# Four graph layers on eight graphs: row maxima as a 1025th score column, and a newly computed order

**Trace summary.** One profiled execution on the slowest core, in us unless ns is written; L12 is line 12 of the kernel. 1 busy time (PEld: TensorE's weight loads), 2 busy tenths in 40 slices (PEclk: granted clock), 3 DMA queues, 4 the chain that ended last, 5 costly groups with the idle time before them and its releaser, 6 DMA issues.

```text
span 1245.6 us, 22912 instructions
## 1 busy us (share of the span) xinstructions
PE 1136.1 (91%) x7796; PEld 1013.0 (81%) x7796; DVE 955.7 (77%) x2509; ACT 831.6 (67%) x1236; POOL 489.0 (39%) x251
## 2 busy tenths in 40 slices
PE   4789999889998999899989879999998999989997
PEld 3678888877887889797888779887798788878987
DVE  4994687786777888867877878897579688577887
ACT  2465675855857678585755757885566767456887
POOL 4530012990018920389101794496001694011000
PEclk9799999999999999999989888999999999999999
DMA  9000210003000310004000130010030010000001
GB/s 310 31 1 1 84 53 1 19 18 135 2 1 1 103 67 2 1 2 169 1 2 1 38 133 1 2 35 1 1 136 1 1 35 2 1 1 1 2 2 34
DMA packets 30225, 44.53 MB, mean 36 GB/s; under 512 B 3361, under 2 KB 21921, under 8 KB 30113
## 3 DMA queue, kind: packets, MB, share of 16 engines
q1 hardware_dynamic: 27696, 42.48, 9.6%
q10 hardware_dynamic: 2416, 0.59, 0.2%
HBM read 38.87 MB, written 4.19 MB: 35 GB/s over the span
## 4 chain that ended last, share of the span: by engine, by line
PE 71%; DVE 14%; issue 7%; ACT 6%; SPq 1%; DMA 1%; DVEq 0%; POOL 0%; ACTq 0%
PE psum L665 24%; PE psum L682 14%; PE psum L538 10%; PE psum L543 7%; PE psum L545 6%; PE psum L544 6%; PE psum L615 3%; DVE scores L958 3%; ACT turned L781 1%; DVE gru_r L1032 1%; ACT scores L775 1%; DVE stats L885 1%; ACT h_nat L739 1%; PE psum L623 1%; SPq L1132 1%
## 5 line engine op out<-in xcount | busy, mean ns | idle before, releaser
L665 PE MATMUL psum<-vals,turned 128*128 128x129 f32 x3072 | 424.2, 285 | 16.9 <-ACT turned L781 10.9
L665 PEld LDWEIGHTS psum<-vals,turned 128*128 128x128 f32 x3072 | 384.6, 196 | 29.3 <-ACT turned L781 8.4
L958 DVE CUSTOM_DVE_ANT_0 scores<-psum,mask 128x1024 f32<-128x1024 f32 x192 | 234.1, 1220 | 51.3 <-PE psum L538 33.2
L775 ACT ACTIVATE scores<-scores,shift_by 128x1024 f32<-128x1024 f32 x192 | 219.3, 1148 | 25.4 <-DVE shift_by L968 14.3
L1089 POOL TENSOR_SCALAR mask<-adj_in 128x1024 bf16<-128x1024 int32 x53 | 196.7, 3711 | 70.6 <-DVE top L958 63.9
L781 ACT ACTIVATE turned<-psum 128x512 f32<-128x512 f32 x309 | 174.9, 593 | 65.2 <-PE psum L538 63.8
L1081 POOL TENSOR_SCALAR rstd<-mean_var 128x4 f32<-128x4 f32 x64 | 14.0, 218 | 518.4 <-DVE mean_var L891 500.0
L538 PE MATMUL psum<-ident_r,scores_r 128*128 128x128 f32 x1536 | 183.4, 258 | 20.9 <-ACT scores L775 14.2
L1094 POOL TENSOR_SCALAR edges<-adj_in 128x1024 fp32r<-128x1024 int32 x52 | 194.0, 3745 | 8.0 <-DVE mask L872 7.1
L768 ACT ACTIVATE scores<-scores,s_col 128x1024 f32<-128x1024 f32 x128 | 146.4, 1149 | 56.6 <-DVE top L958 53.0
L538 PEld LDWEIGHTS psum<-ident_r,scores_r 128*128 128x128 f32 x1536 | 155.6, 143 | 28.2 <-ACT scores L775 11.1
(11 more groups left out here) (141 smaller groups left out, 1952.0 us busy)
## 6 DMA issues: line engine op xcount, KB each, us to landing
adj_in<-in_adj SPq DMA_DIRECT2D x32, 1024.0 KB, 9.0
xs<-in_x SPq DMA_DIRECT2D x16, 256.0 KB, 3.1
out_x<-h_nat SPq DMA_DIRECT2D x16, 256.0 KB, 2.4
raw_w_hh<-in_L_gnn_w_hh SPq DMA_DIRECT2D x1, 192.0 KB, 9.2
raw_weight<-in_L_gnn_weight SPq DMA_DIRECT2D x1, 192.0 KB, 9.5
raw_w_ih<-in_L_gnn_w_ih ACTq DMA_DIRECT2D x1, 192.0 KB, 9.6
raw_W<-in_L_gnn_W ACTq DMA_DIRECT2D x2, 64.0 KB, 6.1
w_vals<-in_L_gnn_W ACTq DMA_DIRECT2D x2, 64.0 KB, 9.3
```

What stands on the lines that cost most here:

```text
L665: m = pe.matmul(acc(k, L, t), tile_of(turned_of(k, L, t), i), vals[k][:, i, 0:VW], start=t % 2 == 0 and i == 0, stop=i == T - 1, skip_grou ...
L775: act.activation(p, p, ACT.Exp, bias=shift_by[k][:, t:t + 1]).then_inc(*signal("probs", k, L, t))
L958: dve.tensor_tensor_reduce(scores_of(k, L, t), logit.rearrange("p b n -> p (b n)"), mask[k][:, t, :], 1.0, LOWEST, ALU.add, ALU.max, top[k ...
```

**Timings so far.**

| | before |
|---|---|
| median of three runs | 1245.71 us (1242.72 to 1246.55) |
| profiled execution: its time, its span | 1248.28 us, 1245.6 us |
| mean granted TensorE clock | 0.966 of full speed |
| busy: TensorE, VectorE, ScalarE, GpSimd | 91%, 77%, 67%, 39% |
| the chain that ended last, by engine | TensorE 71%, VectorE 14%, "issue" 7%, ScalarE 6% |
| TensorE busy in the first 31 us | 13.85 us |

**Computes.**

```python
h = relu(layernorm(x)); x = x + L0(h, adj)   # and so on for L1, L2, L3
# L0 (att0): e = leaky_relu(Ax^T + Ay + (h W a12)(h W)^T, 0.2); e = where(adj > 0, e, -9e15)
#            elu(h W_1 + softmax(e) @ h @ W_2)
# L1 (gru):  3 times: aggr = A^T @ (h @ weight[i]); h = gru_cell(aggr, h)
# L2 (att2): e = Wh a1 + (Wh a2)^T, masked, no leaky_relu; elu(softmax(e) @ Wh)
# L3 (att3): Wh = h W_w^T + W_b; e = leaky_relu(Wh1 + Wh2^T, 0.2), masked; elu(softmax(e) @ Wh)
```

**Patch.** The score tiles get eight more columns, and the row maximum is written to column 1024 of its tile. In att0 and att3 ScalarE takes the leaky slope over 1025 columns, waits for that, and writes the negated 1025th column as the exponential's bias; VectorE's `less` is left there only in att2, as one operation, with the negated first logit part (`s1_minus`) made once for each graph. Some prices of the scheduler, its price for VectorE and all the leads are new, the setup has a lead of its own, and the scheduler is told that `vals` of a layer comes after the last reading of the same buffer by an earlier one.

```diff
@@
     GRU_LAYERS = p1["weight"].shape[0]
     VW = D + 1
     CW = D + 2
+    SW = N + 8
     CHUNK = 2
     CHUNKS = T // CHUNK
     SLOTS = range(2)
@@
 
         SCORES = 3
         at = (nc.sbuf_base + 31) // 32 * 32
-        sb("scores_place", [P, SCORES * N + 8])
-        scores = nc.alloc_sbuf_tensor_at("scores", [P, SCORES, N], F32, offset=at)
-        scores_r = nc.alloc_sbuf_tensor_at("scores_r", [P, SCORES, N], F32R, offset=at)
+        sb("scores_place", [P, SCORES * SW + 8])
+        scores = nc.alloc_sbuf_tensor_at("scores", [P, SCORES, SW], F32, offset=at)
+        scores_r = nc.alloc_sbuf_tensor_at("scores_r", [P, SCORES, SW], F32R, offset=at)
         gru_hn_at = (nc.sbuf_base + 31) // 32 * 32
         sb("gru_hn_place", [P, 2 * N + 8])
         gru_hn = [nc.alloc_sbuf_tensor_at(f"gru_hn{k}", [P, N], F32, offset=gru_hn_at + 4 * N * k) for k in SLOTS] * PAIRS
@@
         shift = [sb(f"shift{k}", [P, T]) for k in SLOTS] * PAIRS
         minus_half = sb("minus_half", [P, T])
         s1_col = [sb(f"s1_col{k}", [P, T]) for k in SLOTS] * PAIRS
-        top = [sb(f"top{k}", [P, T]) for k in SLOTS] * PAIRS
-        less = [sb(f"less{k}", [P, T]) for k in SLOTS] * PAIRS
+        s1_minus = [sb(f"s1_minus{k}", [P, T]) for k in SLOTS] * PAIRS
         shift_by = [sb(f"shift_by{k}", [P, T]) for k in SLOTS] * PAIRS
         rsum = [sb(f"rsum{k}", [P, T]) for k in SLOTS] * PAIRS
 
@@
             "load_x": {"SP": 0.5}, "load_adj": {"SP": 4.5}, "store": {"SP": 0.5},
             "mask": {"DVE": 0.62, "POOL": 3.7}, "edges": {"DVE": 0.62, "POOL": 3.7},
             "stats": {"DVE": 0.8}, "mean_var": {"DVE": 0.33}, "rstd": {"POOL": 1.4}, "shift": {"DVE": 0.2},
-            "h_nat": {"ACT": 0.8, "DVE": 0.6}, "turn": {"PE": 0.23}, "hT": {"ACT": 0.5, "DVE": 0.6},
+            "h_nat": {"ACT": 0.8, "DVE": 0.6}, "turn": {"PE": 0.38}, "hT": {"ACT": 0.5, "DVE": 0.6},
             "hT_split": {"DVE": 1.15}, "nat_split": {"DVE": 1.06}, "q": {"PE": 0.7}, "q_hi": {"ACT": 0.59}, "q_lo": {"DVE": 0.67},
             "vals": {"PE": 0.45}, "vals_out": {"ACT": 0.36, "DVE": 0.34}, "s1": {"DVE": 0.42}, "own": {"PE": 0.9}, "own_out": {"ACT": 0.52, "DVE": 0.6},
-            "s2": {"PE": 0.46}, "logits": {"PE": 1.48}, "best": {"DVE": 1.18}, "less": {"DVE": 0.36}, "leaky": {"ACT": 1.06}, "probs": {"ACT": 1.05},
-            "pturn": {"PE": 0.23}, "keep": {"ACT": 0.5, "DVE": 0.61}, "weigh": {"PE": 0.9}, "mixed": {"DVE": 0.6},
+            "s2": {"PE": 0.65}, "logits": {"PE": 1.48}, "best": {"DVE": 1.18}, "less": {"DVE": 0.22}, "leaky": {"ACT": 1.32}, "probs": {"ACT": 1.05},
+            "pturn": {"PE": 0.37}, "keep": {"ACT": 0.5, "DVE": 0.61}, "weigh": {"PE": 0.9}, "mixed": {"DVE": 0.6},
             "elu": {"ACT": 0.54}, "x": {"DVE": 1.4},
             "gather": {"PE": 0.95}, "sum_hi": {"ACT": 0.5, "DVE": 0.6}, "sum_lo": {"DVE": 0.61},
             "gate": {"PE": 1.4}, "gate_out": {"ACT": 0.64}, "r_n": {"DVE": 0.65}, "n_sum": {"DVE": 0.61}, "n": {"ACT": 0.68},
             "h_less_n": {"DVE": 0.61}, "z_part": {"DVE": 0.7}, "state": {"DVE": 0.66}, "state_hi": {"ACT": 0.65, "DVE": 0.45},
-            "state_lo": {"DVE": 0.61, "POOL": 1.6}, "back": {"PE": 0.23}, "nat_hi": {"ACT": 0.5, "DVE": 0.6}, "nat_lo": {"DVE": 0.6},
+            "state_lo": {"DVE": 0.61, "POOL": 1.6}, "back": {"PE": 0.35}, "nat_hi": {"ACT": 0.5, "DVE": 0.6}, "nat_lo": {"DVE": 0.6},
             "x_gru": {"DVE": 0.6}, "setup": {"PE": 0.4}, "setup_out": {"DVE": 0.5}}
         LANDING = {"load_x": 4.0, "load_adj": 5.0, "store": 3.0}
         LATENCY = {"PE": 0.25, "ACT": 0.15, "DVE": 0.15, "POOL": 0.15, "SP": 0.1}
-        HEAD_START = (163, -7, 67, 0, 87, -50, 10, -5)
-        DVE_PRICE = 0.5
+        HEAD_START = (1057, 263, 391, 115, 172, 157, 85, 75)
+        SETUP_LEAD = 1304.0
+        DVE_PRICE = 0.36
 
         needs, holds = {}, {}
 
@@
                     list_attention_steps(k, L)
 
         def list_attention_steps(k, L):
+            user_of_vals = {"att0": ("weigh", k - 2, "att3", T - 1, H - 1) if k >= 2 else None, "att2": None, "att3": ("weigh", k, "att2", T - 1, H - 1)}[L]
             for g, r in enumerate(GROUPS):
                 weights = [("setup_out", "v0")] if L == "att0" else [("setup_out", "v23"), ("setup_out", "W3")]
-                step("vals", k, L, g, after=[("hT", k, L, h) for h in sorted({t // TH for t in r})] + weights, takes=("bank", (k, L, "vals", g), 1), until=[("vals_out", k, L, g)])
+                step("vals", k, L, g, after=[("hT", k, L, h) for h in sorted({t // TH for t in r})] + weights + [user_of_vals], takes=("bank", (k, L, "vals", g), 1), until=[("vals_out", k, L, g)])
                 step("vals_out", k, L, g, after=[("vals", k, L, g)])
             step("s1", k, L, after=[("vals_out", k, L, g) for g in range(len(GROUPS))])
             if L == "att0":
@@
                     step("logits", k, t, after=[(s, k, h) for s in ("q_hi", "q_lo") for h in range(H)], takes=("bank", (k, "logits", t), 2), until=[("best", k, L, t)])
                 step("best", k, L, t, after=[("logits", k, t) if L == "att0" else ("s2", k, L), ("mask", k, t), ("best", k, L, t - 1) if t else None],
                      takes=("scores", (k, L, t), 1), until=[("pturn", k, L, t, h) for h in range(H)])
-                step("less", k, L, t, after=[("best", k, L, t), ("s1", k, L)])
-                if L != "att2":
+                if L == "att2":
+                    step("less", k, L, t, after=[("best", k, L, t), ("s1", k, L)])
+                else:
                     step("leaky", k, L, t, after=[("best", k, L, t), ("s1", k, L)])
-                step("probs", k, L, t, after=[("less", k, L, t), ("leaky", k, L, t) if L != "att2" else None])
+                step("probs", k, L, t, after=[("less" if L == "att2" else "leaky", k, L, t)])
                 for h in range(H):
                     step("pturn", k, L, t, h, after=[("probs", k, L, t)], takes=("bank", (k, L, "pturn", t, h), 1), until=[("keep", k, L, t, h)])
                     step("keep", k, L, t, h, after=[("pturn", k, L, t, h), ("keep", k, L, t - 1, 0) if t else None], takes=("turned", (k, L, t), 1), until=[("weigh", k, L, t, i) for i in range(H)])
@@
                 c = cost(name)
                 far = max((ahead[u] for u in users[name]), default=0.0)
                 ahead[name] = far + min(c.values()) + LANDING.get(name[0], 0.1)
-            rank = {name: ahead[name] + HEAD_START[0 if name[0].startswith("setup") else name[1]] for name in needs}
+            rank = {name: ahead[name] + (SETUP_LEAD if name[0].startswith("setup") else HEAD_START[name[1]]) for name in needs}
 
             free = {"PE": 3.0, "DVE": 1.0, "ACT": 9.0, "POOL": 3.0, "SP": 0.7}
             units = {"bank": [0.0] * 8, "scores": [0.0] * SCORES, "turned": [0.0] * 2}
@@
             return psum[:, b:b + 2, :]
 
         def scores_of(k, L, t):
-            return scores[:, place["scores", (k, L, t)][0], :]
+            return scores[:, place["scores", (k, L, t)][0], 0:N]
+
+        def top_of(k, L, t):
+            return scores[:, place["scores", (k, L, t)][0], N:N + 1]
+
+        def scores_and_top(k, L, t):
+            return scores[:, place["scores", (k, L, t)][0], 0:N + 1]
 
         def turned_of(k, L, t):
             return turned[:, place["turned", (k, L, t)][0], :]
@@
                 act.activation(half_of(extra[k], h), bank_of(k, "own", h), ACT.Copy).then_inc(*signal("own_out", k, h))
 
             def leaky(k, L, t):
-                p = scores_of(k, L, t)
+
+                p = scores_and_top(k, L, t)
                 if t == 0:
                     act.wait_ge(*made("s1", k, L))
                 act.wait_ge(*made("best", k, L, t))
-                act.activation(p, p, ACT.Prelu, bias=s1_col[k][:, t:t + 1], alpha=ALPHA).then_inc(*signal("leaky", k, L, t))
+                act.activation(p, p, ACT.Prelu, bias=s1_col[k][:, t:t + 1], alpha=ALPHA).then_inc(*act_s.done("leaky_row", k, L, t))
+                act.wait_ge(*act_s.last())
+                act.activation(shift_by[k][:, t:t + 1], top_of(k, L, t), ACT.Copy, scale=-1.0).then_inc(*signal("leaky", k, L, t))
 
             def probs(k, L, t):
                 p = scores_of(k, L, t)
-                if L != "att2":
-                    act.wait_ge(*made("leaky", k, L, t))
-                act.wait_ge(*made("less", k, L, t))
+                act.wait_ge(*made("less" if L == "att2" else "leaky", k, L, t))
                 act.activation(p, p, ACT.Exp, bias=shift_by[k][:, t:t + 1]).then_inc(*signal("probs", k, L, t))
 
             def keep(k, L, t, h):
@@
                     dve.wait_ge(*made("vals_out", k, L, g))
                 dve.tensor_copy(s1_col[k][:], vals[k][:, :, D]).then_inc(*dve_s.done("s1_col", k, L))
                 dve.wait_ge(*dve_s.last())
+                if L == "att2":
+                    dve.tensor_scalar(s1_minus[k][:], s1_col[k][:], -1.0, None, ALU.mult).then_inc(*dve_s.done("s1_minus", k, L))
```

(10 more changed lines are left out.)

**Outcome.** Faster: a run takes 3.7% less time than it did.

The kernel takes 1200.62 us, median of four runs (1196.94 to 1203.0), against 1246.13 us before in the same comparison: a ratio of 0.963, 95% interval 0.9589 to 0.9671.

What follows compares the result with a forecast made beforehand. The prediction took TensorE, busy 1136.1 of 1245.6 us, as the bound. Closing about a sixth of its gaps, some 15 to 18 us, gave 1245.7 - 16 = about 1230 us, range 1208 to 1252 us.

Steps and rivals of the forecast that it cites:

- the order as the larger part: All engines: the new order and freer VectorE fill recurrent stalls with another graph's attention; together some 15 to 18 us.
- the change can only reach the 109.5 us in which TensorE is idle: TensorE: no matmul is added or removed, so only its 109.5 idle us of 1245.6 us can shrink.
- about a sixth of the gaps: TensorE's idle gaps: the new order and the freer VectorE close this share, some 15 to 18 us.
- the plan priced small transposes too low: Scheduler: the old plan's prices for small transposes and ScalarE row passes were too low; no separate size given.
- The step about VectorE: VectorE: 81 us of small operations behind row maxima go, 16 us return in att2, about 65 us net.
- The rival for slower: ScalarE's copies delay exponentials and turned probabilities; TensorE's 25 us of waits rise 17 us, to 1262 us; chance slower 0.18.
- the 27 us estimated: ScalarE: 128 one-column copies are added, at most 55 us, estimated at half that; latency mostly hidden.

**Why the prediction was wrong.**

The direction was right, and so was its naming of the order as the larger part. The size was not: 16 us were forecast, 45.5 us came.

**The main cause is the order, planned with new prices and new leads.** The kernel before with only the scheduler's prices and leads changed, and the extra dependency, took 1211.13 us, ratio 0.9701 (0.9672 to 0.973): 37.5 us of gain without the new operations. The whole change has 0.963 (0.9589 to 0.9671), so the new operations add about 0.7%, 9 us, once the order is planned for each; the two intervals leave some 3 to 15 us for it. That share may be too large, as the leads of the run with the old operations were looked for only near the new ones.

**The step that failed first: "the change can only reach the 109.5 us in which TensorE is idle".** The prediction took TensorE's 1136.1 busy us as a floor, because no matmul is added or removed. It was 1117.0 us after, 19.1 us less, and the sum had put that term at nothing. The floor hangs on the clock: TensorE was busy at half the clock for 72.0 us before and for 25.7 us after, and half of that difference, 23 us, is at most what the same work saves at the full clock (an estimate). The trace of before shows how it hangs on the waits: after 3.97 us of idleness TensorE worked the next seven microseconds at 0.52 of full speed. Fewer waits so shorten the busy time as well.

**The step that failed second: "about a sixth of the gaps".** Idle TensorE time fell by 31.6 of 109.5 us, 29%. The sixth had no row under it. That the plan priced small transposes too low was right, and the trace of before shows by how much (start and length in us):

```profile
727.03 1.90 PE L538 MATMUL psum<-ident_r,scores_r 128*128 128x128 f32 x20
728.77 1.12 PE L665 MATMUL psum<-vals,turned 128*128 128x129 f32 x8
```

From the first of these twenty transposes to the next matmul it is 1.74 us, 0.35 us for the four that make one step of the scheduler; the median of such steps at the full clock is 0.37 us. The plan before priced the step at 0.23, the new one at 0.37. There are 384 such steps. (The 1.90 us overlap with the matmul that starts at 728.77, so busy times of groups, divided by their steps, come out too long here.) A plan too short on its busiest engine hands the other engines an order for a TensorE that is further on than the real one. This link from prices to order is argued and not shown by itself. What is shown, all with the new operations: with old prices and old leads (and without the extra dependency) the kernel took 1245.63 us, with the new leads and the old prices 1229.4 us, with the new prices and the old leads 1232.35 us, and with both new 1200.62 us. Each alone gives about a third of the gain, and the last third comes only with both. That leads which fit one set of prices do not fit another is a likely reason, and not shown.

**The step about VectorE was right in its parts and told nothing of the time.** Some 65 us net were to leave VectorE; 81 us left and 14.8 us came back. With the new operations put into the old order, tile for tile, VectorE was 55.7 us freer and the time was 1245.63 us, ratio 0.9987 (0.9971 to 1.0003): no gain that can be measured. What freed time on VectorE is worth hangs on the order around it. In the order of after, where a stretch has VectorE 98% busy (48.72 of 49.8 us), the old operations put back cost 40 us (1241.37 us), and two like them in att0 and att3 that write tiles nobody reads cost some 33 us (1236.03 us). But that 40 us isn't what the operations are worth: planned for, as above, they cost about 9 us.

**The rival for slower did not come.** It had ScalarE's copies hold up the exponentials and the turned probabilities, so that TensorE's 25 us of waits for them grow by 17 us. The copies took 26.0 us, near the 27 us estimated, and in the old order these waits did grow, by 9.1 us (14.2 to 19.0 and 10.9 to 15.2 us), but the time stayed the same; with the new order they fell to 10.4 and 6.2 us.

What stays open is which feature of the new order does the work: how the stages of two graphs are laid beside each other, the 39 copies moved to VectorE, or the leads between graphs. All of them move together with the plan, and none was changed alone; the extra dependency, too, was in every kernel with a new plan and never alone.

**What to carry to other kernels.**

When an order is computed from prices, compare each price with the trace, from the start of a step to the start of what follows it. Here new prices and new leads were worth 37.5 us with the old operations, while 55.7 us less VectorE work in the old order was worth nothing that can be measured. Judge a removed operation with an order planned for each variant; in a fixed order the same edit looked like 0 us in one and 40 us in the other. And where the granted clock is below full speed, count each wait of TensorE that closes together with the slow work that followed it, since busy time isn't a floor then.

**What the runs showed of the hardware that was not expected.**

ScalarE's pass over 1025 columns in place took 1145 ns after, against 1149 ns for 1024 columns before: the odd extra column costs nothing that can be seen.

```profile
L778 ACT ACTIVATE scores<-scores,s_col 128x1025 f32<-128x1025 f32 x128 | 146.6, 1145 | 34.3 <-DVE scores L970 30.1 <-DVE shift L906 3.2 <-DVE rsum L991 0.8
```

```profile
L768 ACT ACTIVATE scores<-scores,s_col 128x1024 f32<-128x1024 f32 x128 | 146.4, 1149 | 56.6 <-DVE top L958 53.0 <-DVE shift L896 3.1
```

A copy of a single column on ScalarE is busy 203 ns, about what a VectorE operation of the bias takes here (160 to 246 ns), so moving such an operation from one to the other, one for one, saves no busy time.
